# Sorted expert tiles without padding, with seven repeated steps, in a routed feed-forward kernel

## The edit

The pairs are laid end to end in 32 full tiles. Each of the 32 steps takes the expert of its tile's first row, and its scatter drops the rows that lie past that expert's range. Seven more steps, one for each of the experts 1 to 7, redo the tile in which that expert's range begins, with that expert's weights, and scatter only the rows of that expert. The rows of those tiles are not gathered again: they are copied in SBUF by plain transfers of SyncE at a run-time offset, so each gathered tile has a buffer of its own, and all 32 stay. Indices come from the low bits of the inverse matmul's result, offset by a large constant. Part of the index work moves into the first seven steps.

```diff
-    NTILE = (PAIRS + E * (P - 1)) // P
-    NT40 = NTILE + 1
+    NTILE = PAIRS // P
+    NCUT = E - 1
+    NSTEP = NTILE + NCUT
-    ZB = 12
+    AHEAD = 10
...
+        rows_sb = sb("rows_sb", [P, NTILE * H])
+        z_in = rows_sb[:, :].rearrange("p (n h) -> p n h", h=H)
+        z_cut = y_second[:, 0:NCUT, :]
...
+            sp.wait_ge(off_done, 2)
+            _, cut_at = nc.values_load_multi_w_load_instructions(
+                step_off[0:1, NTILE:NSTEP], engines=[mybir.EngineType.SP], min_val=0, max_val=(NTILE - 1) * H,
+                skip_runtime_bounds_check_because="a tile number of up to 31")
+            sp.wait_ge(d_lo_done, 2 * KT)
+            for t in range(NTILE):
+                sp.wait_ge(gathered[t], DMA)
+            for j in range(NCUT):
+                sp.dma_start(z_cut[:, j, :], rows_sb[:, bass.ds(cut_at[j], H)]).then_inc(cut_in[j], DMA)
...
             def gather(t):
-                if t >= ZB:
-                    pool.wait_ge(zt_ready, t - ZB + 1)
                 pool.indirect_dma_start(
-                    out=z_in[:, t % ZB, :], out_offset=None, in_=z_dram,
+                    out=z_in[:, t, :], out_offset=None, in_=z_dram,
                     in_offset=bass.IndirectOffsetOnAxis(ap=gather_idx[:, t:t + 1], axis=0),
-                ).then_inc(gathered[t % ZB], DMA)
+                ).then_inc(gathered[t], DMA)
...
             pool.wait_ge(gidx_done, 1)
-            for t in range(ZB):
+            for t in range(AHEAD):
                 gather(t)
             pool.wait_ge(sidx_done, 1)
             for t in range(NTILE):
-                if t + ZB < NTILE:
-                    gather(t + ZB)
+                if t + AHEAD < NTILE:
+                    gather(t + AHEAD)
+                scatter(t)
+            pool.wait_ge(cut_idx_done, 1)
+            for t in range(NTILE, NSTEP):
                 scatter(t)
...
-            routed(dve.tensor_scalar(slots_e[:, :], num_bank, HALF, MAGIC, ALU.add, ALU.add))
-            routed(dve.tensor_tensor_scan(first_slot[:, 1:E + 1], minus_magic[:, :], slots_e[:, :], 0.0,
-                                          ALU.add, ALU.add))
+            routed(dve.tensor_tensor_scan(first_slot[:, 1:E + 1], zeros_e[:, :], num_bank, 0.0, ALU.add, ALU.add))
...
-            routed(dve.tensor_scalar(tok_abs[:, :].bitcast(I32), inv_bank.bitcast(I32), 0x7FFFFFFF, None,
-                                     ALU.bitwise_and))
-            dve.tensor_scalar(gather_idx[:, :], tok_abs[:, :], 1.0, -1.0, ALU.max, ALU.add).then_inc(gidx_done, 1)
-            routed(dve.tensor_scalar(pad_far[:, :], tok_abs[:, :], 0.0, FAR, ALU.is_equal, ALU.mult))
-            routed(dve.tensor_scalar(second_off[:, :], inv_bank, 0.0, float(TOK), ALU.is_lt, ALU.mult))
-            routed(dve.scalar_tensor_tensor(row_out[:, :], tok_abs[:, :], -1.0, pad_far[:, :], ALU.add, ALU.add))
-            dve.tensor_tensor(scatter_idx[:, :], row_out[:, :], second_off[:, :], ALU.add).then_inc(sidx_done, 1)
+            inv_bits = inv_bank.bitcast(I32)
+            dve.tensor_scalar(gather_idx[:, :], inv_bits, TOK - 1, None, ALU.bitwise_and).then_inc(gidx_done, 1)
+            routed(dve.tensor_scalar(row_int[:, :], inv_bits, PAIRS - 1, None, ALU.bitwise_and))
...
                 ht_low(t)
+                if t == 1:
+                    routed(dve.scalar_tensor_tensor(cut_far[:, :, :], exp_cmp[:, :, :], FAR, cuts, ALU.mult, ALU.add))
+                    routed(dve.tensor_reduce(range_end[:, :], cut_far[:, :, :], AX_X, ALU.min))
+                    routed(dve.tensor_tensor(past_end[:, :], slot_iota[:, :], range_end[:, :], ALU.is_ge))
+                if t == 2:
+                    routed(dve.tensor_copy(row_out[:, :], row_int[:, :]))
+                    dve.scalar_tensor_tensor(scatter_idx[:, 0:NTILE], past_end[:, :], FAR, row_out[:, :],
+                                             ALU.mult, ALU.add).then_inc(sidx_done, 1)
...
+                if t == 4:
+                    routed(dve.tensor_scalar(cut_round[:, :], first_slot[:, 1:E], -HALF, MAGIC, ALU.add, ALU.add))
+                    routed(dve.tensor_scalar(cut_tile[:, :], cut_round[:, :], -MAGIC, float((NTILE - 1) * P),
+                                             ALU.add, ALU.min))
+                    dve.tensor_scalar(step_off[:, NTILE:NSTEP], cut_tile[:, :], float(H // P), None, ALU.mult
+                                      ).then_inc(off_done, 1)
+                if t == 5:
+                    routed(dve.tensor_tensor(in_cut[:, :, :], tiles, per_cut(cut_tile[:, :]), ALU.is_equal))
+                    routed(dve.tensor_tensor(in_cut[:, :, :], in_cut[:, :, :],
+                                             row_out[:, :].unsqueeze(1).broadcast_to((P, NCUT, NTILE)), ALU.mult))
+                    routed(dve.tensor_reduce(row_cut[:, :], in_cut[:, :, :], AX_X, ALU.add))
+                if t == 6:
+                    routed(dve.scalar_tensor_tensor(cut_pad[:, 0, :], cut_tile[:, :], slot_iota[:, 0:1],
+                                                    first_slot[:, 1:E], ALU.add, ALU.is_lt))
...
+            weight_at = offsets + [e * WE for e in range(1, E)]
+            rows_of = [z_in[:, t, :] for t in range(NTILE)] + [z_cut[:, j, :] for j in range(NCUT)]
...
             def z_transposed(t):
-                pe.wait_ge(gathered[t % ZB], (t // ZB + 1) * DMA)
+                if t < NTILE:
+                    pe.wait_ge(gathered[t], DMA)
+                else:
+                    pe.wait_ge(cut_in[t - NTILE], DMA)
```

More of the change, by code:

```diff
@@ L41, in sorted_ffn_kernel @@
     YB = 8
+    AHEAD = 10
     FAR = 65536.0
     JC = 8
-    assert C == D == 32 and KT == 2 and E == 8 and IH <= P and NTILE < NT40 <= NT
+    assert C == D == 32 and KT == 2 and E == 8 and IH <= P and PAIRS % P == 0
     x_v = x.rearrange("(g q) c t -> (q c) g t", q=Q)
@@ L73, in sorted_ffn_kernel @@
         w_lo = sb("w_lo", [P, KT, E * WE], F32R)
-        xt_sb = sb("xt_sb", [P, KT, TOK])
-        z_rows = sb("z_rows", [P, G, H])
+        rows_sb = sb("rows_sb", [P, NTILE * H])
+        xt_sb = rows_sb[:, 0:KT * TOK].rearrange("p (k n) -> p k n", k=KT)
+        z_rows = rows_sb[:, KT * TOK:KT * TOK + G * H].rearrange("p (g h) -> p g h", g=G)
+        z_in = rows_sb[:, :].rearrange("p (n h) -> p n h", h=H)
+        silu_g = sb("silu_g", [P, 2, I])
+        hid = sb("hid", [P, 2, I])
         xr_sb = sb("xr_sb", [P, G, E])
@@ L84, in sorted_ffn_kernel @@
         pos_h = sb("pos_h", [P, P, JC], F16)
-        tile_iota = sb("tile_iota", [P, NT40])
-        tile_h = sb("tile_h", [P, NT40, 2 * G], F16)
+        tile_iota = sb("tile_iota", [P, NTILE])
+        tile_h = sb("tile_h", [P, NTILE, 2 * G], F16)
         tok_iota = sb("tok_iota", [P, G])
-        tok_sign = sb("tok_sign", [P, 2, G], F16)
+        tok_pick = sb("tok_pick", [P, 2, G], F16)
         left = sb("left", [P, G, E])
@@ L94, in sorted_ffn_kernel @@
         count = sb("count", [P, E, G], BF16)
-        slots_e = sb("slots_e", [P, E])
-        minus_magic = sb("minus_magic", [P, E])
+        zeros_e = sb("zeros_e", [P, E])
         first_slot = sb("first_slot", [P, E + 1])
@@ L102, in sorted_ffn_kernel @@
         slot_pos = sb("slot_pos", [P, 2 * G], F16)
-        in_tile = sb("in_tile", [P, NT40, 2 * G], F16)
-        in_tile_tok = sb("in_tile_tok", [P, NT40, 2 * G], F16)
+        in_tile = sb("in_tile", [P, NTILE, 2 * G], F16)
+        in_tile_tok = sb("in_tile_tok", [P, NTILE, 2 * G], F16)
         at_pos = sb("at_pos", [P, 2 * G // JC, P, JC], F16)
[L106 to L114, removed]
+        spare = left[:, :, :].rearrange("p g e -> p (g e)").rearrange("p (n t) -> p n t", t=NTILE)
+        slot_iota = sb("slot_iota", [P, NTILE])
+        cut_far = sb("cut_far", [P, NTILE, NCUT])
+        range_end = spare[:, 0, :]
+        past_end = spare[:, 1, :]
+        cut_round = sb("cut_round", [P, NCUT])
+        cut_tile = sb("cut_tile", [P, NCUT])
+        in_cut = cut_far[:, :, :].rearrange("p t n -> p (t n)").rearrange("p (n t) -> p n t", n=NCUT)
+        row_cut = sb("row_cut", [P, NCUT])
+        cut_pad = sb("cut_pad", [P, 2, NCUT])
+        row_int = sb("row_int", [P, NTILE], I32)
+        magic_l = sb("magic_l", [1, P], F16)
+        magic_r = sb("magic_r", [1, NTILE], F16)
+        row_out = spare[:, 2, :]
+        gather_idx = sb("gather_idx", [P, NTILE], I32)
+        scatter_idx = sb("scatter_idx", [P, NSTEP], I32)
+        exp_cmp = sb("exp_cmp", [P, NTILE, E - 1])
+        exp_sum = spare[:, 3, :]
+        step_off = sb("step_off", [P, NSTEP], I32)
         exp2 = sb("exp2", [P, G])
@@ L122, in sorted_ffn_kernel @@
         ht_lo = sb("ht_lo", [P, 2, KT, P], F32R)
-        work = xt_sb[:, :, :].rearrange("p k n -> p (k n)")
-        z_in = work[:, 0:ZB * H].rearrange("p (n h) -> p n h", h=H)
         y_sb = cond_diag[:, :, :, :].rearrange("p g q d -> p (g q d)").rearrange("p (n h) -> p n h", h=H)
-        silu_g = work[:, ZB * H:ZB * H + 2 * I].rearrange("p (n i) -> p n i", i=I)
```

(101 more changed lines are left out.)

## The computation

```python
z = einsum('bct,bcd->bdt', x, weights[itok])            # 2048 tokens of H = 256
probs = softmax(einsum('bsh,he->bse', z, Wr))            # E = 8 experts
topk_w, topk_idx = top_k(probs, 2); topk_w = topk_w / sum(topk_w)
combine = sum over k of topk_w[k] * one_hot(topk_idx[k], E)
h = silu(einsum('bsh,ehi->besi', z, Wg)) * einsum('bsh,ehi->besi', z, Wu)   # I = 176
y = einsum('besi,eih->besh', h, Wd)
out = x + einsum('bse,besh->bsh', combine, y)
```

## Where the time went without the edit

| | before |
|---|---|
| time, median of 3 runs (lowest to highest) | 161.43 us (161.29 to 161.85) |
| profiled execution: its own time, span | 161.87 us, 160.1 us |
| TensorE matmul busy | 120.7 us, 75% of the span |
| VectorE busy | 89.1 us, 56% |
| ScalarE busy | 75.1 us, 47% |
| GpSimd busy | 82.3 us, 51% |
| GpSimd gathers (line 319) | 39, mean 1001 ns |
| GpSimd scatters (line 326) | 39, mean 997 ns |
| DMA issue to landing: final loads into gu_stage | 256 KB each, median 7.5 us |
| chain that ended last | PE 55%, DVE 19%, DMA 11%, issue 5%, POOL 4% |

### One profiled run, no edit

How to read it: one execution, slowest core, us unless ns; L and a number is a source line. 1 busy time by engine, 2 the same in 40 slices (tenths; PEclk the granted TensorE clock), 3 DMA queues, 4 the chain that set the end, 5 groups by cost and what they waited for, 6 DMA issues and landing times.

```text
span 160.1 us, 3082 instructions
## 1 busy us (share of the span) xinstructions
PE 120.7 (75%) x853; PEld 112.0 (70%) x853; DVE 89.1 (56%) x227; ACT 75.1 (47%) x194; POOL 82.3 (51%) x91
## 2 busy tenths in 40 slices
PE   6689897980799999999999999999998981000000
PEld 6689895770589999999999999999987961000000
DVE  1153878899975554554555545545435440038992
ACT  3115988897145556556565565565535550000000
POOL 2800000005887777777777777777777777400000
PEclk9999999995579999999999999999999998555555
DMA  3989986771333333243333233232334222079996
GB/s 93 262 236 315 347 208 203 274 267 33 98 88 107 101 101 99 67 119 96 113 94 103 84 115 102 71 102 94 113 90 97 100 73 98 1 259 321 378 384 232
DMA packets 20619, 24.59 MB, mean 154 GB/s; under 512 B 2522, under 2 KB 18266, under 8 KB 20604
## 3 DMA queue, kind: packets, MB, share of 16 engines
q1 hardware_dynamic: 12428, 10.63, 21.5%
q0 software_dynamic: 3824, 9.58, 19.7%
q10 hardware_dynamic: 4352, 4.20, 7.6%
HBM read 16.00 MB, written 9.31 MB: 158 GB/s over the span
## 4 chain that ended last, share of the span: by engine, by line
PE 55%; DVE 19%; DMA 11%; issue 5%; POOL 4%; ACT 2%; SPq 2%; POOLq 1%; DVEq 0%; ACTq 0%
PE ps_a L727 22%; PE ps_b L749 16%; PE ps_b L737 6%; PE ps_a L715 5%; DMA gu_stage<-y_dram 4%; DMA x_sb<-x 4%; POOL y_dram L326 3%; PE ps_a L639 3%; DMA y_dram<-cond_diag,scatter_idx 3%; DVE x_sb L609 3%; DVE x_sb L614 3%; DVE w_lo L474 2%; PE ps_b L630 2%; DVE at_pos L536 2%; DVE w_lo L479 1%
## 5 line engine op out<-in xcount | busy, mean ns | idle before, releaser
L319 POOL DMA_INDIRECT xt_sb<-z_dram,gather_idx x39 | 39.0, 1001 | 41.4 <-DVE gather_idx L549 29.8
L326 POOL DMA_INDIRECT y_dram<-cond_diag,scatter_idx x39 | 38.9, 997 | 11.9 <-issue 10.1
L585 DVE TENSOR_TENSOR ht_lo<-ps_b,ht_hi 88x256 fp32r<-88x256 f32 x39 | 16.4, 421 | 25.7 <-ACT ht_hi L412 25.7
L727 PE MATMUL ps_a<-w_hi,zt_hi 128*128 x78 | 23.5, 383 | 0.6 <-ACT zt_hi L393 0.6
L400 ACT ACTIVATE xt_sb<-ps_a 128x176 f32<-128x176 f32 x39 | 12.4, 317 | 23.8 <-PE ps_a L727 23.6
L406 ACT ACTIVATE cond_diag<-ps_b 128x256 f32<-128x256 f32 x39 | 15.0, 384 | 17.9 <-PE ps_b L749 11.7
L578 DVE TENSOR_TENSOR xt_sb<-ps_a,xt_sb 128x176 f32<-128x176 f32 x39 | 13.3, 341 | 16.8 <-ACT xt_sb L400 16.8
L749 PE MATMUL ps_b<-w_hi,ht_hi 88*128 x78 | 18.9, 323 | 1.4 <-ACT ht_hi L412 1.4
L727 PE MATMUL ps_a<-w_lo,zt_hi 128*128 x78 | 19.4, 331 | 0.0
L727 PE MATMUL ps_a<-w_hi,zt_lo 128*128 x78 | 19.3, 328 | 0.0
L715 PE MATMUL ps_a<-ident,xt_sb 128*128 128x128 f32 x78 | 15.4, 280 | 4.4 <-DVE w_lo L562 4.4
(11 more groups left out here) (110 smaller groups left out, 170.2 us busy)
## 6 DMA issues: line engine op xcount, KB each, us to landing
x_sb<-x SPq DMA_DIRECT2D x4, 512.0 KB, 6.7
z_dram<-z_rows SPq DMA_DIRECT2D x4, 512.0 KB, 3.4
gu_stage<-y_dram SPq DMA_DIRECT2D x8, 256.0 KB, 7.5
d_stage<-y_dram ACTq DMA_DIRECT2D x8, 256.0 KB, 7.6
out<-x_sb ACTq DMA_DIRECT2D x8, 256.0 KB, 5.7
gu_stage<-w_gate SPq DMA_DIRECT2D x4, 352.0 KB, 5.5
gu_stage<-w_up SPq DMA_DIRECT2D x4, 352.0 KB, 7.0
d_stage<-w_down SPq DMA_DIRECT2D x4, 352.0 KB
```

What stands on the lines that cost most here:

```text
L319: pool.indirect_dma_start(out=z_in[:, t % ZB, :], out_offset=None, in_=z_dram, in_offset=bass.IndirectOffsetOnAxis(ap=gather_idx[:, t:t + ...
L326: pool.indirect_dma_start(out=y_dram, out_offset=bass.IndirectOffsetOnAxis(ap=scatter_idx[:, t:t + 1], axis=0), in_=y_sb[:, t % YB, :], in ...
L585: dve.tensor_tensor(ht_lo[0:IH, t % 2, :, :].rearrange("p k s -> p (k s)"), ht_bank[t % 2], ht_hi[0:IH, t % 2, :, :].rearrange("p k s -> p ...
L727: last = pe.matmul(gu_bank[t % 2], zt[:, t % 2, k, :], w[:, k, bass.ds(offsets[t], GU)], start=(m == 0), stop=(m == len(parts) - 1))
```

## Measured

New time over old: 0.9711, so faster.

| | before | after |
|---|---|---|
| time, median (lowest to highest) | 161.64 us (161.29 to 162.33), 4 runs | 157.28 us (155.68 to 158.83), 4 runs |
| ratio to before, 95% interval | | 0.9711 (0.9637 to 0.9786) |
| profiled execution: time, span | 161.87 us, 160.1 us | 157.84 us, 156.1 us |

What follows compares the result with a forecast made beforehand. GpSimd's transfers and TensorE's 39 steps were taken to set the end together. With the last result near 131.8 us plus 1.3 + 2.1 us, landing falls from 139.6 to 135.2, about 4.4 us less: 157.0 us, range 155.2 to 159.2.

Steps and rivals of the forecast that it cites:

- GpSimd is some 4 us late at the end, and seven transfers (9.1 us) are more than its lag, so the end passes to TensorE: End of kernel: GpSimd, about 4 us behind TensorE's last result, loses seven gathers of 1.30 us, so TensorE ends last.
- TensorE was also held back by 1.5 us before: TensorE's late steps: without stalls the last first-matmul starts at 127.3 us, not 128.82, so 1.5 us go.
- The steps start 1.2 us earlier, because VectorE has less to do before the weights' low halves, on which the first step waits: Before the first step: VectorE loses four small operations (0.8 us) and some rounding, adds one mask; steps start 1.2 us earlier.
- New index work overruns VectorE's slack by 1.2 us: Steps 1, 4, 5 and 6: added index work exceeds VectorE's half microsecond of slack per step, costing an estimated 1.2 us.
- The last scatter lands 3.4 us after the last result: End of kernel: the last scatter is issued at once and lands about 1.3 + 2.1 us later (handover and transfer).
- The strongest way to slower: copies of the repeated tiles that come late: Step 32: copies issued near 110 us, taking 7.5 us and queueing, stall TensorE over 5 us; about 163 us; slower 0.04.
- The forecast of the end: Last scatter's landing: at 135.2 us instead of 139.6, about 4.4 us less, with final loads and sums moving along.
- the forecast 1.5 us on TensorE's side: TensorE's last result: in SBUF near 131.8 us, against 133.31 us before.

## Review

### Why the prediction was right

The main cause of the gain is that GpSimd's list of indirect transfers is no longer what ends last. Before, 78 of them at 1.30 us each ran without a pause from 37.14 us, and the last scatter started 4.24 us after its data were ready. After, there are 71, GpSimd, once the gathers are done, catches up with TensorE at 125.38 us, and the last scatter starts 0.78 us after its data. Two runs show it from both sides: with the seven gathers put back in the new kernel it took 162.74 us, and with seven gathers left out of the old kernel that took 157.06 us, against 157.3 to 157.9 us for the change itself and 161.6 us for the kernel before. DMA moved 24.59 MB before and after, so fewer bytes are not the cause. The layout without padding is worth something only as a way to save those transfers; TensorE's 39 steps and 120 us stay.

Point by point:

- *GpSimd is some 4 us late at the end, and seven transfers (9.1 us) are more than its lag, so the end passes to TensorE.* Right. After the change GpSimd is idle for 1.04 us before the last scatter, waiting for ScalarE's copy of TensorE's last result.
- *TensorE was also held back by 1.5 us before.* Right: steps 33 to 36 (counted from 0) took 2.45, 3.11, 2.39 and 2.35 us there, 1.46 us over four steps of 2.21. ScalarE waited for a scatter to free one of the eight result buffers, as the timeline of the kernel before shows:

```profile
116.93 0.38 ACT L406 ACTIVATE cond_diag<-ps_b 128x256 f32<-128x256 f32 x1 [0.94 <-DMA y_dram<-cond_diag,scatter_idx]
...
120.03 0.38 ACT L406 ACTIVATE cond_diag<-ps_b 128x256 f32<-128x256 f32 x1 [1.84 <-DMA y_dram<-cond_diag,scatter_idx]
```

  After, no step from step 31 on is over 2.2 us.
- *The steps start 1.2 us earlier, because VectorE has less to do before the weights' low halves, on which the first step waits.* Wrong in its path: TensorE's first step moved by only 0.26 us, from 40.34 to 40.08. VectorE saved even more than forecast, the low halves were there 1.80 us earlier (38.49 instead of 40.29 us), but the step then waited for the first gather, and that gather for the store of the tokens; it started at 37.22 us, no earlier than before (37.14). With gathers that need no such store the first step started at 39.00 us, when the low halves were there. The profile before named the gather indices as what released the first gather at 37.14 us, though these were ready at 36.36 us, 0.78 us earlier; in the run whose gathers need no store this handover took 0.28 us. That is a sign that another wait came last. Whether it was the store in the kernel before too is not shown: its last store was issued at 32.95 us, and its four stores landed 2.8 to 4.5 us after their issue.
- *New index work overruns VectorE's slack by 1.2 us.* Right, and near in size: steps 2 to 7 took 2.67, 2.24, 2.27, 2.21, 2.94 and 2.33 us, 1.4 us over six steps of 2.21, while the kernel before lost 0.1 us there. Without the wide operations the same stretch shrank by 1.1 us.
- *The last scatter lands 3.4 us after the last result.* It was 2.95 us (0.78 + 2.17).
- *The strongest way to slower: copies of the repeated tiles that come late.* They did not. The first was issued at 109.42 us, half a microsecond earlier than feared, they landed 4.0 us after their issue and not the 7.5 us of the final loads, and TensorE took up the first of them at 114.42 us without a wait, some 1.0 us after it had landed:

```profile
109.42 5.79 SPq L305 DMA_DIRECT2D d_stage<-rows_sb  x7
...
114.42 0.38 PE L777 MATMUL ps_a<-ident,d_stage 128*128 128x128 f32 x2
```

The forecast of the end (a landing at 135.2 us; measured 135.84) came out as near as it did partly by luck, because two errors partly cancelled: TensorE's last result was 1.1 us later than forecast, for want of the earlier start, and the final scatter was 0.45 us quicker. Of the forecast 1.5 us on TensorE's side, 0.42 us arrived; the gain is nearly all GpSimd's.

The seven repeated tiles still need a transfer each, but from SyncE's queue. The Trainium skill, "Trainium Kernel Development and Optimization", section "Key Constraints", says that transfers from several engines' queues share the same DMA engines and that issuing from several saves only the issuing engine's time. The traces agree that issuing is what was short here: from 72 to 100 us the DMA engines were busy for 0.33 of the time before and 0.32 after, while GpSimd's issuing had no pause before.

### What to carry to other kernels

Count what an engine issues, not only its busy share: GpSimd stood at 51% busy in the page, and yet, with 0.30 us between its transfers, it was full for 100 us and ended last. Before a gain is credited to a new layout, take the transfers that it saves out of the old kernel alone and time that. When work moves ahead of a step, look for the next wait of that step: a row whose named releaser was done 0.78 us earlier, where such a handover otherwise took 0.28 us, probably waited for something else.

### What the runs showed of the hardware that was not expected

TensorE's granted clock fell to half (1.2 GHz instead of 2.4) while it sat idle before its first step, and came back some microseconds after the steps had begun; when it did so differed between executions. After the change, by windows (start:end, length, busy time and instructions of PE, of PE's weight loads, of DVE, ACT and POOL, granted clock with 1.00 for 2.4 GHz, DMA share, GB/s), TensorE has no work from 35 to 36 us and the clock comes back between 46 and 47 us:

```profile
35.00:36.00 1.00, 0.00 (x0) 0.00 (x0) 0.74 (x1) 1.00 (x3) 0.00 (x0) 0.93 0.01 1
36.00:46.00 10.00, 5.01 (x17) 4.16 (x18) 8.27 (x11) 3.90 (x7) 7.26 (x6) 0.50 0.23 63
46.00:47.00 1.00, 1.00 (x10) 0.98 (x9) 0.36 (x2) 0.52 (x2) 0.69 (x2) 0.95 0.09 33
```

In the run with gathers from x the half clock ended already between 44 and 45 us:

```profile
38.00:44.00 6.00, 4.08 (x14) 3.21 (x15) 5.78 (x8) 2.15 (x5) 4.68 (x4) 0.50 0.30 87
44.00:45.00 1.00, 1.00 (x9) 0.98 (x7) 1.00 (x2) 0.23 (x1) 0.92 (x1) 0.90 0.36 111
```

and in the profiled execution without the wide index work only between 48 and 49 us:

```profile
39.00:48.00 9.00, 6.49 (x23) 5.57 (x24) 6.25 (x9) 2.16 (x6) 7.48 (x6) 0.50 0.26 76
48.00:49.00 1.00, 1.00 (x8) 1.00 (x8) 0.42 (x1) 0.21 (x1) 0.70 (x2) 0.74 0.31 102
```

From the first matmul of step 1 to that of step 2 it took 2.91, 2.53 and 3.70 us in these three, and 2.69 us in a second profiled execution of the kernel after. This may be why single executions of that kernel range from 155.68 to 158.83 us: in its ten timed executions the mean granted clock was 0.906 to 0.910 in the four under 157 us and 0.899 to 0.904 in the six above 157.5 us. Two executions are profiled, so the others' first steps are not shown.

The repeated steps, whose place in the weights is fixed in the program and not read from a register, took 2.17 us each after the change (first matmuls at 115.54, 117.71 and 119.88 us), against 2.21 us of the others. In the run with the seven gathers put back the same steps took 2.17 us as well, until the result buffers ran short, though GpSimd still issued gathers beside them; and in the kernel before without its last seven gathers the last seven steps, with offsets from registers and no gathers beside them, took 2.20 to 2.26 us. So the gathers do not make the difference. Whether it is the fixed place, or that the rows come from another buffer, was not tried.
